# A two-layer graph network on one core: messages made once per edge and loaded by tile, instead of gathered and multiplied per slot

## The edit

- All 100 dense blocks are placed ahead of the first sort's last merge. Before it, the slots of the first 64 partitions hold the edges' source slots in order of node; from them the node and the partner of every edge are read (`low_facts`).
- From there on, GpSimd gathers the partner row of each edge (198 tiles of 128 rows, 99 pairs); each is turned, multiplied by W0 and given the bias, and stored with its node's number as a 257th element in `msg_dram`. Some pairs run in the last merge, some between the facts, the rest under the start of the second sort.
- In the first stage SyncE loads, for each tile of slots, 128 consecutive messages at an offset that it reads into a register (the count of source slots before the tile). `eq` now compares the message's node with the slots' nodes, which are broadcast to all partitions as float32 (`node_bc`) instead of uint8 segments; `outside` shuts out messages that belong to other tiles.
- A pair of tiles in the first stage has two sums of 256 columns in place of four of 128 and four products with W0. GpSimd gathers the own rows alone.
- Bias and counts are no longer added per slot; facts that served them are gone. The rows at tile edges go to the seam by way of `edge_dram`. Edges are loaded in 50 rows of 500 to each half of the partitions.

```diff
-    EP = 125
+    EP = 50
+    LOW = P // 2
+    CP = -(-(E + P) // (2 * P))
+    MW = D + 1
...
+        msg_dram = dram("msg_dram", [2 * CP * P, D + 64])
...
-        SPACE = 3.65
+        SPACE = 3.1
+        CP_SORT = sum(kind == "pair" for kind, _, _ in woven(NA, SPACE))
+        CP_KEYS, CP_BEFORE, CP_CARRY, CP_CARRIED, CP_FACTS, CP_INDEX = (CP_SORT + n for n in (2, 4, 6, 8, 9, 12))
...  (woven, after the dense blocks)
+            yield "low", 0, False
+            n, v = 0, 0
+            for kind, arg, two in events[top:]:
+                yield kind, arg, two
+                n += kind == "step"
+                if kind == "step" and n >= 5:
+                    yield "pair", v, False
+                    v += 1
...  (SyncE)
+            def store_messages(v):
+                q = v % HP
+                sp.wait_ge(edge_added, v + 1)
+                sp.dma_start(msg_dram[2 * v * P:2 * (v + 1) * P, 0:MW].rearrange("(t s) d -> s t d", s=P),
+                             sums[:, 2 * q:2 * q + 2, :]).then_inc(msg_out[q], 16)
...
+            def nodes(i):
+                if i >= 2:
+                    sp.wait_ge(same_done, HP * (i - 1))
+                sp.dma_start(node_bc[:, i % 2, :, :], keys_dram[P + i * (G * P):P + (i + 1) * (G * P)].partition_broadcast(P)
+                             ).then_inc(node_in, 16)
...
+            def before(i):
+                return nc.values_load_multi_w_load_instructions(before_i[0:1, G * i:G * i + G], engines=[mybir.EngineType.SP],
+                                                                min_val=0, max_val=E)[1]
+            def load_messages(i, q, at):
+                if i > 0:
+                    sp.wait_ge(got_used, G * (i - 1) + 2 * q + 2)
+                for j in (2 * q, 2 * q + 1):
+                    sp.dma_start(got[:, j, :], msg_dram[bass.ds(at[j], P), 0:MW]).then_inc(msg_in[q], 16)
...  (SyncE, the stage)
-            def first_stage(i, following, head=False, tail=False):
+            def first_stage(i, head=False, tail=False):
+                more = not tail and i + 1 < NB
+                at = before(i + 1) if more else None
                 for q in range(HP):
-                    if q == 1 and not tail:
-                        segments(i + 1, following)
+                    if more:
+                        load_messages(i + 1, q, at)
+                    if q == 2 and not tail:
+                        store_sums(i, 0)
+                    if q == 0 and not head:
+                        store_sums(i - 1, 1)
                     if within(q, 3, head, tail):
                         store_x1t(*lagged(i, q, 3))
                     if within(q, 4, head, tail):
                         store_rows(0, *lagged(i, q, 4))
...
+                    if q == HP - 1 and not tail and i + 2 < NB:
+                        nodes(i + 2)
...  (GpSimd)
+            gp.wait_ge(low_done, 1)
+            for v in range(CP):
+                if v >= HP:
+                    gp.wait_ge(edge_turned, v - HP + 1)
+                for j in (2 * (v % HP), 2 * (v % HP) + 1):
+                    gp.indirect_dma_start(got[:, j, 0:D], None, x[:, :],
+                                          bass.IndirectOffsetOnAxis(edge_index[:, 2 * v + j % 2:2 * v + j % 2 + 1], 0)
+                                          ).then_inc(edge_in[v % HP], 16)
             for i in range(NB):
                 for q in range(HP):
-                    for j in (2 * q, 2 * q + 1):
-                        if i > 0:
-                            gp.wait_ge(got_used, G * (i - 1) + j + 1)
-                        gather(got[:, j, :], x[:, :], G * i + j, PARTNER, got_in[j])
                     if i > 0:
                         gp.wait_ge(added, HP * (i - 1) + q + 1)
                     for j in (2 * q, 2 * q + 1):
-                        gather(own[:, j, :], x[:, :], G * i + j, OWN, own_in[j])
+                        gather(own[:, j, :], x[:, :], G * i + j, OWN, own_in[q])
...  (TensorE)
+            def edge_turn(v):
+                pe.wait_ge(edge_in[v % HP], 32 * (v // HP + 1))
+                if v > 0:
+                    pe.wait_ge(edge_copied, v)
+                for j in (2 * (v % HP), 2 * (v % HP) + 1):
+                    for c in range(C):
+                        mm = pe.transpose(bank[7][:, ((j % 2) * C + c) * P:((j % 2) * C + c + 1) * P],
+                                          got[:, j, c * P:(c + 1) * P], ident[:, :])
+                mm.then_inc(edge_turned, 1)
+            def edge_tick(v):
...
+                if v + 1 < CP:
+                    edge_turn(v + 1)
+                pe.wait_ge(edge_copied, v + 1)
+                if v >= 2:
+                    pe.wait_ge(edge_added, v - 1)
+                for j in (2 * (v % HP), 2 * (v % HP) + 1):
+                    for c in range(C):
+                        mm = pe.matmul(bank[4 + 2 * (v % 2)][:, (j % 2) * D:(j % 2 + 1) * D],
+                                       x1t[:, j, c * P:(c + 1) * P], w0t[:, c, :], start=(c == 0), stop=(c == C - 1))
+                mm.then_inc(edge_mul, 1)
...
+            def sum_messages(i, q):
+                n = HP * i + q
+                if i > 0:
+                    pe.wait_ge(sums_kept, n - HP + 1)
+                pe.wait_ge(same_done, n + 1)
+                pe.wait_ge(msg_in[q], 32 * i + 32)
                 for j in (2 * q, 2 * q + 1):
-                    pe.wait_ge(eq_done, 2 * i + j // HP + 1)
-                    pe.wait_ge(got_in[j], 16 * i + 16)
-                    for c in range(C):
-                        mm = pe.matmul(bank[q % 2][:, ((j % 2) * C + c) * P:((j % 2) * C + c + 1) * P],
-                                       got[:, j, c * P:(c + 1) * P], eq[:, j, :], start=True, stop=True)
-                    mm.then_inc(got_used, 1)
+                    pe.matmul(bank[q][:, (j % 2) * D:(j % 2 + 1) * D], eq[:, j, :], got[:, j, 0:D],
+                              start=True, stop=True).then_inc(got_used, 1)
-            def messages(i, q):
...
-                for j in (2 * q, 2 * q + 1):
-                    for c in range(C):
-                        mm = pe.matmul(bank[b][:, (j % 2) * D:(j % 2 + 1) * D],
-                                       agg[:, j, c * P:(c + 1) * P], w0t[:, c, :], start=(c == 0), stop=(c == C - 1))
-                mm.then_inc(h_done, 1)
...  (VectorE)
+            def edge_tick(v):
+                q = v % HP
+                pair = slice(2 * q, 2 * q + 2)
+                ve.wait_ge(low_done, 1)
+                if v >= HP:
+                    ve.wait_ge(msg_out[q], 16 * (v // HP))
+                ve.wait_ge(edge_mul, v + 1)
+                ve.tensor_tensor(sums[:, pair, 0:D], bank[4 + 2 * (v % 2)][:, :].rearrange("p (g d) -> p g d", g=2),
+                                 bias_bc[:, :].unsqueeze(1).to_broadcast([P, 2, D]), ALU.add)
+                ve.tensor_copy(sums[:, pair, D:MW], edge_node[:, 2 * v:2 * v + 2].unsqueeze(2)).then_inc(edge_added, 1)
...
+            def same_node(i, q):
+                n = HP * i + q
+                pair = slice(2 * q, 2 * q + 2)
+                ve.wait_ge(msg_in[q], 32 * i + 32)
...
+                ve.tensor_tensor(label[:, pair], got[:, pair, D:MW].rearrange("p g l -> p (g l)"),
+                                 outside[:, G * i + 2 * q:G * i + 2 * q + 2], ALU.max).then_inc(label_done, 1)
...
+                ve.tensor_tensor(eq[:, pair, :], node_bc[:, i % 2, pair, :], label[:, pair].unsqueeze(2).to_broadcast([P, 2, P]),
+                                 ALU.is_equal).then_inc(same_done, 1)
...
-            def add_bias(i, q):
-                for j in (2 * q, 2 * q + 1):
-                    ve.wait_ge(own_in[j], 16 * i + 16)
-                    ve.scalar_tensor_tensor(own[:, j, :], bias_bc[:, :], count[:, bass.ds(G * i + j, 1)],
-                                            own[:, j, :], ALU.mult, ALU.add).then_inc(biased, 1)
...
+            def add_sums(i, q):
+                n = HP * i + q
+                ve.wait_ge(own_in[q], 32 * i + 32)
+                ve.wait_ge(sums_kept, n + 1)
...
+                ve.tensor_tensor(x1[:, pair, :], own[:, pair, :], sums[:, pair, 0:D], ALU.add).then_inc(added, 1)
```

More of the change, by code:

```diff
@@ L132, in gnn_kernel @@
         seam_node = sb("seam_node", [P, A], I32)
-        got = sb("got", [P, G, D])
+        got = sb("got", [P, G, MW])
+        label = sb("label", [P, G])
+        node_bc = sb("node_bc", [P, 2, G, P])
+        sums = sb("sums", [P, G, MW])
         own = sb("own", [P, G, D])
@@ L204, in gnn_kernel @@
         carry_turned = sem("carry_turned")
+        low_v = sem("low_v")
+        low_set = sem("low_set")
+        low_turned = sem("low_turned")
+        low_done = sem("low_done")
+        edge_in = [sem(f"edge_in{q}") for q in range(HP)]
+        edge_turned = sem("edge_turned")
+        edge_copied = sem("edge_copied")
+        edge_mul = sem("edge_mul")
+        edge_added = sem("edge_added")
+        msg_in = [sem(f"msg_in{q}") for q in range(HP)]
```

(154 more changed lines are left out.)

386 lines of the change are left out of this document (188 added, 198 removed).

## The program it belongs to

```python
def _L0_gnn_ref(x, edge_index, W, b):
    h = jnp.einsum('nd,od->no', x, W) + b
    row, col = (edge_index[0], edge_index[1])
    msgs = h[col]
    return jax.ops.segment_sum(msgs, row, num_segments=h.shape[0])

def _L1_gnn_ref(x, edge_index, weights):
    src, dst = (edge_index[0], edge_index[1])
    def spmm(z):
        out = jnp.zeros_like(z).at[dst].add(z[src])
        return out.at[src].add(z[dst])
    zs = [x]
    for _ in range(1, weights.shape[0]):
        x = spmm(x)
        zs.append(x)
    return jnp.einsum('knf,kfo->no', jnp.stack(zs), weights)

edge_index = jnp.stack([src, dst])
x = _layernorm(x + _L0_gnn_ref(x, edge_index, L0_gnn_W, L0_gnn_b), axis=-1)
x = _layernorm(x + _L1_gnn_ref(x, edge_index, L1_gnn_weights), axis=-1)
return x
```

## Where the time went without the edit

| what | before |
|---|---|
| time, median of 3 | 3964.06 us (3963.38 to 3965.06) |
| profiled execution | 3961.39 us, span 3959.6 us |
| busy share of the span | PE 89%, DVE 55%, ACT 37%, POOL 60% |
| first sort, last step | ends near 572 us |
| first stage, gathers of rows of x | first at 623.8 us, last at 1666.0 us |
| first gather of the next stage | 1725.1 us |
| DMA moved | 1000.12 MB, 253 GB/s on average |

### Its profile

The page is one execution under the profiler, slowest core; times in us unless marked ns, Lnnn a source line. Parts: engine busy times, 40 slices in busy tenths (PEclk is TensorE's granted clock), DMA queues, the critical chain, the costliest instruction groups (busy, mean ns, idle before and its releaser), DMA issues. The chain is left out here.

```text
span 3959.6 us, 66680 instructions
## 1 busy us (share of the span) xinstructions
PE 3513.9 (89%) x17711; PEld 3058.7 (77%) x17711; DVE 2185.9 (55%) x5155; ACT 1446.5 (37%) x3543; POOL 2369.0 (60%) x2386
## 2 busy tenths in 40 slices
PE   7888866899999999979999799999799997988880
PEld 6777755788888888868888688888688886877770
DVE  8999987988878766611111011111377665555550
ACT  5666642344344444412222122222133332555550
POOL 0000006777777777647777477777477775656667
PEclk9999987999999999989999899999899998999995
DMA  5555544667666677659999699999699997999994
GB/s 183 192 181 188 185 140 130 195 207 207 200 199 205 206 210 211 206 172 316 317 315 319 214 305 318 316 317 316 195 320 317 319 313 271 344 342 353 348 346 163
DMA packets 513938, 1000.12 MB, mean 253 GB/s; under 512 B 75078, under 2 KB 256418, under 8 KB 507470
## 3 DMA queue, kind: packets, MB, share of 16 engines
q1 hardware_dynamic: 372238, 598.95, 44.3%
q0 software_dynamic: 113856, 298.15, 25.8%
q10 hardware_dynamic: 27648, 100.68, 6.7%
HBM read 595.99 MB, written 413.78 MB: 255 GB/s over the span
## 5 line engine op out<-in xcount | busy, mean ns | idle before, releaser
L567 POOL DMA_INDIRECT got<-r_dram,index x1176 | 1156.9, 984 | 364.9 <-issue 277.1
L824 PE MATMUL bank<-wk,own 128*128 128x256 f32 x4704 | 1213.2, 380 | 5.1 <-DVE seam_res L1610 3.4
L824 PEld LDWEIGHTS bank<-wk,own 128*128 128x128 f32 x4704 | 896.7, 191 | 130.5 <-issue 7.8
L1018 ACT COPY res<-bank 128x512 f32<-128x512 f32 x784 | 459.9, 587 | 1370.8 <-PE bank L827 1157.5
L667 PE MATMUL bank<-wk,dxt 128*128 128x256 f32 x3136 | 733.8, 388 | 39.0 <-ACT dy L929 38.7
L1511 DVE TENSOR_TENSOR eq<-seg_bc,segcol 128x512 f32<-128x512 uint8 x294 | 203.0, 691 | 961.6 <-DMA seg_bc<-seg_dram 560.7
L827 PE MATMUL bank<-got,eq 128*128 128x256 f32 x2352 | 703.6, 381 | 25.2 <-DMA got<-r_dram,index 25.0
L667 PEld LDWEIGHTS bank<-wk,dxt 128*128 128x128 f32 x3136 | 596.7, 195 | 126.5 <-issue 49.5
L827 PEld LDWEIGHTS bank<-got,eq 128*128 128x128 f32 x2352 | 447.4, 191 | 90.6 <-DMA got<-r_dram,index 25.7
L567 POOL DMA_INDIRECT own<-in_x_dram,index x392 | 405.2, 1034 | 121.4 <-issue 117.9
L567 POOL DMA_INDIRECT got<-in_x_dram,index x392 | 397.4, 1014 | 119.4 <-issue 93.2
(11 more groups left out here) (250 smaller groups left out, 3529.6 us busy)
## 6 DMA issues: line engine op xcount, KB each, us to landing
r_dram<-res SPq DMA_DIRECT2D x588, 256.0 KB, 5.1
own<-x1t_dram SPq DMA_DIRECT2D x588, 256.0 KB
dx<-in_x_dram SPq DMA_DIRECT2D x100, 512.0 KB, 3.8
out_dram<-dy SPq DMA_DIRECT2D x100, 512.0 KB, 2.8
x1t_dram<-x1t SPq DMA_DIRECT2D x196, 256.0 KB, 2.3
y_dram<-x SPq DMA_DIRECT2D x196, 256.0 KB
dx<-in_x_dram ACTq DMA_DIRECT2D x96, 512.0 KB, 7.8
out_dram<-dy ACTq DMA_DIRECT2D x96, 512.0 KB, 6.3
```

Of the source, the lines that this page charges most:

```text
L567: gp.indirect_dma_start(dst, None, table, bass.IndirectOffsetOnAxis(index[:, field, t:t + 1], 0)).then_inc(s, 16)
L824: pe.matmul(o, own[:, j, c * P:(c + 1) * P], wk[:, 3 - s, c, :], start=(c == 0), stop=False)
L1018: act.copy(dst[:, 2 * q:2 * q + 2, :].rearrange("p g d -> p (g d)"), bank[b][:, :]).then_inc(w, 1)
```

## A guess before measuring

TensorE was taken to bound the first stage, transfers after the change: 765 us with gaps, starting near 825 instead of 624 and ending near 1590, some 95 us earlier, giving 3868 us, range 3795 to 3950 us.

## Measured

Change in run time: -1.0%.

| what | before | after |
|---|---|---|
| time, median | 3963.87 us (3963.38 to 3965.06) | 3923.32 us (3916.36 to 3927.91) |
| ratio, 95% interval | | 0.9896 (0.9878 to 0.9914) |
| span of the profiled execution | 3959.6 us | 3926.2 us |
| first stage: first gather (before) or first load of messages (after) | 623.8 us | 845.7 us |
| first gather of the next stage | 1725.1 us | 1680.8 us |

The change is faster by 40.6 us where 96 us had been forecast, and the time lies inside the range. The stage is 266 us shorter, but it starts 222 us later; 44 us are left when the next stage begins. The later stages take 2.6 us more and what follows them 8.3 us more in this execution, though neither was touched.

The account below looks back on a forecast made before the run.

Parts of the forecast that it names:

- TensorE binds the first stage: First stage before the change, 624 to about 1685 us: TensorE busy 756 of 800 us, a pair about every 5.4 us.
- Transfers become the limit, 720 us at full share, 765 us with gaps: First stage after the change: 196 us of own rows plus about 525 us on the other queue; 765 us with gaps.
- VectorE 3.6 us a pair, with part of the second sort: First stage after the change: VectorE loses two bias additions per pair, keeps the rest plus part of that sort; 710 us.
- The messages take 265 us, the stage starts near 825: Before the first stage: 99 pairs of gathers at 1.05 us plus 0.30 idle each, from near 550; start 825, not 624.
- rival of half the pace for message rows of 1,028 bytes: First stage: message rows move at half pace, 150 us more transfers, end near 1740, kernel about 4010 us; slower 0.12.

## Review

### Why the forecast had the direction right and the gain more than twice too large

**The main cause of the outcome.** The change halves the gathers in the first stage and takes the products with W0 out of it, which makes the stage with its seam 266 us shorter (1101 to 835 us). It pays with a phase of 285 us in which 99 pairs of edge tiles are gathered, multiplied and stored; only part of it hides under the sort's end, so the stage starts 222 us later. The difference, 44 us, is the gain; the median of the runs shows 40.6. The forecast had some 95 us. Of the 51 us that are missing where the next stage starts, 21 are the later start and about 30 the longer stage, nearly all of the latter from a wait in the second sort that the forecast did not see: with that wait moved out of the way and nothing else changed, the stage was 28 us shorter.

**"TensorE binds the first stage": wrong, and without harm to the sum.** With half of the message products left out of the kernel before, a pair took 5.24 us instead of 5.28. With half of the partner gathers left out it took 4.91 us, TensorE busy 648 of 650 us; with both, 4.61 us. GpSimd's gathers set the old pace: four a pair, 615 us busy, 161 us in pauses of 0.3 us for issue before them and 24 us of waits for TensorE, in 800 us. TensorE's 756 busy us of 800 were those of an engine close behind the limit. GpSimd's 615 looked free because the profile doesn't count issue as busy; the idle time "issue" beside its gathers had to be added. The sum did not suffer, since the change relieves both engines.

**"Transfers become the limit, 720 us at full share, 765 us with gaps": near in number for the second part of the stage, not shown as its reason.** After the second sort a pair took 3.76 us (720 / 196 is 3.67), with the 16 DMA engines busy for 0.97 of the time and 316 GB/s. But SyncE, which issues every transfer there but the gathers, was full as well: of 470 us it issued for 318 and stood for 122 in pauses of about 4 us, one for each block of eight tiles, where its program reads the next offsets into registers. The forecast has no term for it. With 24.6 MB of node labels left out a pair took 3.62 us at share 0.91. The bytes alone would give 0.41 us a pair; 0.14 came, and the labels' issues had cost SyncE 0.13. Which of the two set 3.76 us stays open, so that the forecast came near it may be luck.

**"VectorE 3.6 us a pair, with part of the second sort": the step that failed.** It spread the second sort over the stage as busy time and let the transfers cover it. The busy time came out (121 us for 32 pairs, 3.78 us each, while the sort ran); what was missing is a wait. Each two-word step of that sort is a hand-over: VectorE compares, ScalarE copies the second word, VectorE goes on. ScalarE's program had that copy behind the copy of the last power, which waits for TensorE; TensorE waits for VectorE's norm, and that norm stands behind the sort step: a ring. It existed before, with 12 us of VectorE's waits for that copy; that it cost little there, TensorE and GpSimd being full, was not tried. With them relieved it became the limit: 32 pairs at 5.06 us while the transfers fell to share 0.80. With ScalarE's copy moved ahead of the copy of the last power, and nothing else, the wait fell from 32.6 to 3.9 us, the pace to 4.05 us, the next stage started 24.6 us earlier, and the kernel took 3895.23 us, 28 us less than the change as it stands, or 24 if each is set against the kernel before measured beside it (ratios to before 0.9834 and 0.9896, with intervals that do not touch). Leaving the labels out did not move that stretch at all. So the ring is shown as the cause of about half of the 55 us by which the gain fell short.

**TensorE's clock is part of the ring.** While the sort ran (928 to 1090 us) its granted clock averaged 0.84, a mix of its two levels, 1.2 and 2.4 GHz. In one pair, after 2.17 us of idle before its transposes, the eight matmuls behind them took 3.54 us at a granted clock of 0.58, where the same eight took 1.89 us at 1.00 in the pair before. TensorE has no pause from there to the next result that the sort's copy waits behind, so that copy comes later too. With the copy moved the average was 0.98; no run separates the clock's share of the loss from the wait's. The Trainium skill ("TensorE: Matmul & The Clock Gate", section "What's actually happening") says that the throttled state is the default and activity releases it; the two durations agree with it.

**"The messages take 265 us, the stage starts near 825": 20 us short.** The phase ran from 547 to 832 us, and the first message was loaded at 846. GpSimd was busy for 206 us, paused 49 us for issue, and waited 28 us for TensorE's turns to free its buffers; the forecast had the first two (198 gathers at 1.35 us are 267 us) and not the third. With 95 of the 198 gathers left out the phase took 254 us and the stage began 23 us earlier: the gathers set it, with TensorE's side 0.30 us a pair behind.

**The rival of half the pace for message rows of 1,028 bytes did not come true.** The queue that carries them moved 338 GB/s, against 344 before the change. (The forecast of 3868 us with its 150 us more would be 4018 us, not 4010.)

**What stays open.** In the profiled execution the part after the last stage took 8.3 us longer (646.9 against 638.6 us), with code that is the same but for one buffer. In the six kernels of the experiments, three on either code, the same part took 640 to 644 us, and the executions of the changed kernel spread over 11.6 us; so it looks like spread, but no run was made on it. Whether the transfers or SyncE's program set the 3.76 us a pair after the sort would need a run that relieves SyncE alone, and there is none.

### What to carry to other kernels

When a change relieves the engine that binds a stage, read every wait of the others there before pricing what comes next: short waits in a full stage are the candidates for the new limit, and a hand-over between two engines is priced by what stands ahead of it in the other's program, not by its own duration. For an engine that issues transfers, add the pauses for issue to the busy time before calling it free, and look through the program of one that only issues, like SyncE here, which no row of busy times shows. And work moved ahead of a stage is worth only what is left after its own time on the path: here 222 of 266 us went back.

### What the runs showed of the hardware

A gather of 128 rows took GpSimd 0.94 us at the least, and up to 2.05 us beside VectorE while the messages were made. In the changed kernel's last merge:

```profile
577.37 0.41 DVE L1448 TENSOR_TENSOR quotient<-sort_a 128x256 int32<-128x256 f32 x1
577.71 0.42 DVE L1449 TENSOR_TENSOR sort_b<-sort_a 128x256 f32<-128x256 f32 x1
577.90 2.05 POOL L707 DMA_INDIRECT got<-in_x_dram,edge_index  x1 [0.30 <-issue]
578.04 0.42 DVE L1450 TENSOR_TENSOR sort_b<-sort_a 128x256 f32<-128x256 f32 x1
578.38 0.44 DVE L1455 COPY_PREDICATED sort_b<-quotient,sort_a 128x256 f32<-128x256 int32 x1
578.71 0.44 DVE L1456 COPY_PREDICATED sort_b<-quotient,sort_a 128x256 f32<-128x256 int32 x1
579.05 0.68 DVE L1418 TENSOR_TENSOR sums<-bank,bias_bc 128x512 f32<-128x512 f32 x1
```

The gather lasts through VectorE's run of operations with two operands in SBUF and ends 0.9 us, its length alone, after VectorE turned to one that reads PSUM. Over the 198 edge gathers the mean is 1043 ns with a median of 946: about 19 us of the phase. The Trainium skill ("SBUF — State Buffer", section "SBUF: two separate sides") says that VectorE and GpSimd share one pair of ports under an exclusive lock, which a VectorE operation with two SBUF inputs takes for its whole length against a GpSimd operation that reads SBUF. The longer gather agrees with it, if a gather counts as one that reads SBUF (it takes its row numbers from a tile there, `edge_index`); no run here took VectorE's operations away to show it.
